# Probabilities of the first attention transposed in 32x32 blocks on VectorE, and another order of the tail

## The edit

The transposes of the first attention's probabilities leave TensorE. VectorE makes them instead, from SBUF to SBUF, in five instructions a step that transpose blocks of 32x32: one for the right 32 columns of every slot on all 128 partitions, two for the upper left blocks, and two that carry the lower left blocks (partitions 32 to 63 and 96 to 127) to the upper right. The lower left of the result is zero by the causal mask, and is set to zero once. ScalarE's 16 copies from PSUM fall away. The scores of a pair of sequences now lie in a slot of their own order. GpSimd's next normalization waits for VectorE's transposes instead of TensorE's. In the tail the order of instructions changes on all four engines.

```diff
 SLOT = 64
+BLOCK = 32
 ROWS = SLOT + S
...
-        t_ready, pt_ready = sem("t_ready"), sem("pt_ready")
+        blocks_done, pt_ready, pT_zero = sem("blocks_done"), sem("pt_ready"), sem("pT_zero")
...
                 if not first:
-                    pool.wait_ge(t_ready, s)
+                    pool.wait_ge(pt_ready, s)
...
-            def evac_pT(s):
-
-                act.wait_ge(t_ready, s + 1)
-                act.copy(pT[0:ROWS, :, 0:S],
-                         b_t[0:ROWS, :].rearrange("p (a m) -> p a m", m=SLOT)[:, :, 0:S]).then_inc(pt_ready, 1)
 
...
                         for m in (Q_, K_):
                             split_hi(m, qk_cols(m, 1), w_landed(m, 0))
-                    else:
-                        evac_pT(s - 1)
...
-            split_hi(K_, w1_cols, w_landed(K_, NG))
-            evac_pT(last + 2)
             evac_q2(0)
             exp(last + 3)
             evac_q2(1)
             evac_z_hi_unit(last + 2, 2)
-            evac_pT(last + 3)
             evac_z_hi_unit(last + 3, 3)
             exp2(0)
             place_values(0)
+            split_hi(K_, w1_cols, w_landed(K_, NG))
             act.wait_ge(q2_ready, 2)
             split_hi(V_, half(V_, 0), w_landed(V_, NG))
             split_hi(V_, half(V_, 1), w_landed(V_, NG))
...
             evac_pT2(0)
             evac_q2(2)
             evac_xT(3, x1)
+            place_values(4)
+            act.wait_ge(o_ready, NG * 4)
+            split_hi(O_, half(O_, 0), w_landed(O_, NG))
+            exp2(2)
             evac_z2(0)
-            place_values(4)
-            exp2(2)
+            evac_q2(3)
             place_values(5)
-            evac_q2(3)
+            split_hi(O_, half(O_, 1), w_landed(O_, NG))
+            evac_pT2(1)
             exp2(3)
-            evac_pT2(1)
             place_values(6)
             evac_z2(1)
+            evac_pT2(2)
             place_values(7)
-            evac_pT2(2)
+            evac_z2(2)
             exp2(4)
-            evac_z2(2)
+            exp2(5)
             evac_pT2(3)
-            exp2(5)
             evac_z2(3)
             evac_pT2(4)
             normalize(4)
-            exp2(6)
             evac_z2(4)
             evac_xT(4, x2)
-            evac_pT2(5)
-            act.wait_ge(o_ready, NG * 4)
-            split_hi(O_, half(O_, 0), w_landed(O_, NG))
...
+            def transposes(s, first=False):
+                dve.wait_ge(pn_ready, s + 1)
+                if first:
+                    for r in range(2):
+                        dve.memset(pT[SLOT * r + BLOCK:SLOT * (r + 1), :, 0:BLOCK], 0.0).then_inc(pT_zero, 1)
+                else:
+                    dve.wait_ge(z_ready, s * 2)
+                dve.transpose(pT[:, :, BLOCK:SLOT], probn[:, :, BLOCK:SLOT]).then_inc(blocks_done, 1)
+                for r in range(2):
+                    upper = slice(SLOT * r, SLOT * r + BLOCK)
+                    dve.transpose(pT[upper, :, 0:BLOCK], probn[upper, :, 0:BLOCK])
+                dve.wait_ge(blocks_done, s + 1)
+                for r in range(2):
+                    upper, lower = slice(SLOT * r, SLOT * r + BLOCK), slice(SLOT * r + BLOCK, SLOT * (r + 1))
+                    ins = dve.transpose(pT[upper, :, BLOCK:SLOT], probn[lower, :, 0:BLOCK])
+                ins.then_inc(pt_ready, 1)
+
             def evac_z_lo(s, i):
...
                     row_sums(s)
                     if not begin:
                         evac_z_lo(s - 1, (i - 1) % G)
+                    transposes(s, begin)
                     if begin:
...
             center(last)
             row_sums(last)
             evac_z_lo(last - 1, G - 1)
+            transposes(last)
             add_o(LAST - 1)
             center(last + 1)
             row_sums(last + 1)
             evac_z_lo_unit(last, 0)
+            transposes(last + 1)
             center(last + 2)
             evac_z_lo_unit(last + 1, 1)
             row_sums(last + 2)
+            transposes(last + 2)
 
             def moments(layer, j, added):
 
...
-                    dve.wait_ge(*((p2_zeroed, 1), (t_ready, NH))[p])
+                    dve.wait_ge(*((p2_zeroed, 1), (pt_ready, NH))[p])
...
             evac_xT(1, x1_low)
             center(last + 3)
             row_sums(last + 3)
+            transposes(last + 3)
             evac_z_lo_unit(last + 2, 2)
             max2(0)
             sub2(0)
...
             sums2(3)
             recip2(3)
             max2(5)
+            sub2(5)
             sums2(4)
             recip2(4)
-            sub2(5)
             second_sums(0)
             second_moments(0)
             max2(6)
             sub2(6)
             sums2(5)
             recip2(5)
+            max2(7)
+            evac_xT(4, x2)
+            sub2(7)
             sums2(6)
             recip2(6)
-            evac_xT(4, x2)
-            max2(7)
-            sub2(7)
             second_sums(1)
             second_moments(1)
+            sums2(7)
+            recip2(7)
             add_bias(0)
-            sums2(7)
             center_logits(0)
-            recip2(7)
+            expert_shares(0)
             evac_xT(5, x2)
-            expert_shares(0)
             weigh(0)
             second_sums(2)
             second_moments(2)
             add_bias(1)
...
-            def transposes(s):
-
-                pe.wait_ge(pn_ready, s + 1)
-                for t in range(4):
-                    mm = pe.transpose(b_t[0:ROWS, t * P:t * P + ROWS],
-                                      probn[0:ROWS, 2 * t:2 * t + 2, :].rearrange("p a m -> p (a m)")[:, 0:ROWS],
-                                      ident[0:ROWS, 0:ROWS])
-                mm.then_inc(t_ready, 1)
-
             def scores(s, first=False):
 
                 if not first:
                     pe.wait_ge(mask_done, s)
-                for t, c, r in ((t, c, r) for t in range(4) for c in range(2) for r in range(2)):
-                    b = 4 * t + 2 * r + c
+                for b in range(NB):
+                    pair, r = b // 2, b % 2
                     if b == 0:
                         pe.wait_ge(qk_evac, s * 4 + 2)
                     if b == NB // 2:
                         pe.wait_ge(qk_evac, s * 4 + 4)
                     cols = slice(b * S, (b + 1) * S)
-                    mm = pe.matmul(b_s[SLOT * r:SLOT * r + S, t * P + SLOT * c:t * P + SLOT * c + S],
+                    mm = pe.matmul(b_s[SLOT * r:SLOT * r + S, pair * SLOT:pair * SLOT + S],
                                    qT[:, cols], kT[:, cols], start=True, stop=True)
                 mm.then_inc(s_ready, 1)
 
...
                     if begin:
                         pe.wait_ge(consts, 7)
-                    else:
-                        transposes(s - 1)
                     scores(s, begin)
...
                     pe.wait_ge(mask_done, NH)
-                elif n == 1:
-                    pe.wait_ge(pt_ready, NH)
...
 
             last = LAST * G
             qk_unit(last, 0)
-            transposes(last - 1)
             scores(last)
             pv(last - 1, G - 1, LAST - 1)
             values(LAST)
             project(LAST - 1)
 
             qk_unit(last + 1, 1)
-            transposes(last)
             scores(last + 1)
             pv_unit(last, 0)
 
             qk_unit(last + 2, 2)
-            transposes(last + 1)
             scores(last + 2)
             pv_unit(last + 1, 1)
...
             transpose_x(0)
             transpose_x(1)
             scores(last + 3)
-            transposes(last + 2)
             queries(0)
             queries(1)
             pv_unit(last + 2, 2)
             scores2(0)
-            transposes(last + 3)
             latent_values(0)
             pv_unit(last + 3, 3)
             project_part(2, 0)
             scores2(1)
             project_part(2, 1)
+            project_part(3, 0)
             latent_values(1)
-            project_part(3, 0)
             latent_values(2)
             project_part(3, 1)
+            scores2(2)
+            transpose_x(2)
             latent_values(3)
+            transposes2(0)
             latent_values(4)
-            transpose_x(2)
-            scores2(2)
-            transposes2(0)
             queries(2)
             transpose_x(3)
             pv2(0)
             transposes2(1)
             scores2(4)
...
             out2(4, 1)
             transposes2(5)
             hidden(0)
-            pv2(5)
-            transposes2(6)
             pe.wait_ge(sub2_done, PAIRS)
             pe.wait_ge(w_lo[V_], 2 * NG + 2)
             ranks(0)
             pe.wait_ge(d_small, 48)
             logits(0)
+            pv2(5)
+            transposes2(6)
+            ranks(1)
             pv2(6)
-            ranks(1)
+            transposes2(7)
             transpose_x(5)
             out2(6, 2)
-            transposes2(7)
+            pv2(7)
             hidden(1)
+            ranks(2)
+            logits(1)
             transpose_av(0)
-            pv2(7)
-            ranks(2)
+            out2(7, 3)
```

(62 more changed lines are left out.)

## The program it belongs to

```python
q = jnp.einsum('bsd,hed->bhse', x, W_Q)
k = jnp.einsum('bsd,hed->bhse', x, W_K)
v = jnp.einsum('bsd,hed->bhse', x, W_V)
scores = jnp.einsum('bhse,bhme->bhsm', q, k) * scale
scores = jnp.where(causal, jnp.float32(-1000000000.0), scores)
pattern = jax.nn.softmax(scores, axis=-1)
z = jnp.einsum('bhsm,bhme->bhse', pattern, v)
out = jnp.einsum('bhse,hde->bsd', z, W_O)
...
x = _layernorm(x + _L0_attn_ref(x, ...), axis=-1)
x = _layernorm(x + _L0_xattn_ref(x, ctx_512, ...), axis=-1)
x = _layernorm(x + _L0_ffn_ref(x, ...), axis=-1)
```

## Where the time went without the edit

| | before |
|---|---|
| median of 3 runs | 284.6 us (283.91 to 284.96) |
| profiled execution | 285.32 us |
| its span | 283.6 us |
| TensorE matmul busy | 274.4 us (97%) |
| VectorE busy | 152.0 us (54%) |
| ScalarE busy | 150.0 us (53%) |
| GpSimd busy | 93.6 us (33%) |
| chain that ended last, share of TensorE | 90% |
| 64 transposes of the probabilities on TensorE (L1209) | 9.3 us busy, 267 ns each |
| 16 copies of them by ScalarE (L518) | 8.6 us busy, 537 ns each |
| granted clock of TensorE | 1.0 |

### Its profile

The page is one execution under the profiler, slowest core; times in us unless marked ns, Lnnn a source line. Parts: engine busy times, 40 slices in busy tenths (PEclk is TensorE's granted clock), DMA queues, the critical chain, the costliest instruction groups (busy, mean ns, idle before and its releaser), DMA issues.

```text
span 283.6 us, 8145 instructions
## 1 busy us (share of the span) xinstructions
PE 274.4 (97%) x3404; PEld 242.6 (86%) x3404; DVE 152.0 (54%) x316; ACT 150.0 (53%) x305; POOL 93.6 (33%) x114
## 2 busy tenths in 40 slices
PE   7989999999999999999999999999999998999993
PEld 3768999889999988999998899999898767889992
DVE  3565677711155441115554011555798999467675
ACT  3574676640267754035775403636569956753342
POOL 7514335610126621022662002412313674521003
PEclk9999999999999999999999999999999999999999
DMA  7822900440000161000014100200000000000012
GB/s 204 233 73 82 363 7 3 138 181 15 0 2 2 38 254 31 14 0 2 2 62 164 23 9 2 75 5 0 2 2 3 2 2 2 2 1 2 0 40 92
DMA packets 9459, 15.17 MB, mean 53 GB/s; under 512 B 3600, under 2 KB 6416, under 8 KB 9424
## 3 DMA queue, kind: packets, MB, share of 16 engines
q1 hardware_dynamic: 9280, 14.53, 15.9%
q10 hardware_dynamic: 144, 0.13, 0.1%
HBM read 12.82 MB, written 0.92 MB: 48 GB/s over the span
## 4 chain that ended last, share of the span: by engine, by line
PE 90%; DMA 3%; ACT 2%; DVE 1%; SPq 1%; issue 1%; POOL 0%; POOLq 0%
PE b_qk L1151 30%; PE b_vo L1151 29%; PE b_st L1225 5%; PE b_z L1242 5%; DMA raw<-weights 3%; PE b_st L1151 3%; PE b_st L1209 2%; PE b_z L1465 2%; PE b_qk L1423 2%; PE b_z L1258 2%; PE b_st L1434 2%; PE b_vo L1452 1%; PE b_vo L1391 1%; PE b_z L1151 1%; PE b_vo L1494 1%; PE b_qk L1417 1%
## 5 line engine op out<-in xcount | busy, mean ns | idle before, releaser
L513 ACT COPY qkT<-b_qk 128x448 f32<-128x448 f32 x64 | 34.0, 532 | 55.6 <-PE b_qk L1151 55.2
L396 POOL TENSOR_TENSOR w_l<-raw,w_h 128x256 fp32r<-128x256 f32 (+1 forms) x43 | 41.3, 976 | 48.6 <-ACT w_h L499 48.6
L1151 PE MATMUL b_qk<-xt_h,w_h 128*128 128x448 f32 x120 | 44.3, 369 | 0.0
L1151 PE MATMUL b_qk<-xt_l,w_h 128*128 128x448 f32 x120 | 43.6, 363 | 0.0
L1151 PE MATMUL b_qk<-xt_h,w_l 128*128 128x448 f32 x120 | 43.5, 363 | 0.0
L389 POOL TENSOR_TENSOR probs<-probs,rinv 120x448 f32<-120x448 f32 x16 | 15.1, 942 | 61.8 <-DVE rinv L833 61.8
L822 DVE TENSOR_TENSOR probs<-b_st,mask 120x448 f32<-120x448 f32 x16 | 10.0, 624 | 44.9 <-PE b_st L1225 44.9
L852 DVE TENSOR_TENSOR acc<-b_vo,acc 128x512 f32<-128x512 f32 (+1 forms) x16 | 10.0, 624 | 44.4 <-PE b_vo L1151 44.4
L1151 PE MATMUL b_vo<-w_h,z_h 128*128 128x256 f32 x112 | 31.7, 283 | 0.0
L1151 PE MATMUL b_vo<-w_h,z_l 128*128 128x256 f32 x112 | 31.3, 280 | 0.0
L1151 PE MATMUL b_vo<-w_l,z_h 128*128 128x256 f32 x112 | 31.3, 280 | 0.0
(11 more groups left out here) (182 smaller groups left out, 600.3 us busy)
## 6 DMA issues: line engine op xcount, KB each, us to landing
raw<-weights SPq DMA_DIRECT2D x17, 512.0 KB, 4.6
v<-v SPq DMA_DIRECT2D x56, 16.0 KB
acc<-x SPq DMA_DIRECT2D x1, 896.0 KB, 7.6
raw<-weights SPq DMA_DIRECT2D x2, 384.0 KB, 9.1
out<-acc SPq DMA_DIRECT2D x3, 256.0 KB, 2.2
ctx_raw<-ctxT SPq DMA_DIRECT2D x2, 238.0 KB, 8.8
xraw<-xT SPq DMA_DIRECT2D x2, 224.0 KB, 3.6
xraw<-xT SPq DMA_DIRECT2D x1, 448.0 KB, 5.1
```

The costliest lines, as they stand in the source:

```text
L396: pool.tensor_tensor(cols(w_l), cols(raw), cols(w_h).bitcast(F32), ALU.subtract).then_inc(w_lo[m], 1)
L513: act.copy(dst[:, (n // 2) * HALF:(n // 2 + 1) * HALF], b_qk[n % 2][:, 0:HALF]).then_inc(qk_evac, 1)
L1151: last = pe.matmul(out_, a, b, start=(start and n == 0), stop=(stop and n == len(steps) - 1), **kw)
```

## On the chip

Run time went up by 3.2%.

The changed kernel takes 293.41 us (292.1 to 295.07, four runs) against 284.26 us: a ratio of 1.032, 95% interval 1.027 to 1.038. It is slower by 9 us.

The account below looks back on a forecast made before the run. TensorE, 97% busy, was taken to bound the kernel. From 284.6 us: minus 2.8 (fourteen steps), plus 0.7 (first group), plus 1.8 (tail), minus 1.3 (wait near 227 us) gave 283.0 us, range 280.3 to 286.0.

Parts of the forecast that it names:

- five block transposes take about 2 us a step: VectorE, each step: five instructions of 256 columns at about 0.41 us each, estimated at 2 us a step.
- The strongest way to slower: VectorE, 203 to 242 us: transposes at twice 0.41 us delay the values' product over 1 us a step; ends near 295 us.
- in the first group VectorE falls behind by about 1 us a step: First group: VectorE has 1.04 us to spare, lags about 1 us a step; only the last values' product waits, plus 0.7 us.
- the tail loses a net 1.8 us: Tail: transposes delay the first norm and z's low half; last values' product at 206.3 instead of 204.41; net plus 1.8 us.
- the middle steps keep only 0.2 us each of the 0.70 us: Middle steps: scores' second half waits for ScalarE's last copy; 0.2 us a step gained, some 2.8 us over fourteen steps.
- the new order of the tail wins 1.3 us: Tail: the new order wins back most of TensorE's wait near 227 us, minus 1.3 us.

## Looking back

### Why the prediction missed the side

The kernel was forecast at 283.0 us, 1.6 us faster, and took 293.4 us, 9 us slower. The main cause of the measured outcome is VectorE's block transposes, 2.1 us a step, in the two places where VectorE has too little time to spare: the first group of heads (steps 0 to 3 of 16) and the tail. With that work left out and everything else of the change kept, the waits around it too, the kernel took 283.5 us; with the transposes of the first three and of the last three steps back on TensorE, 286.6 us. Stretches are counted below from mask to mask, the mask being VectorE's first operation on the scores of a step.

*That five block transposes take about 2 us a step, as an estimate from an operation of 256 columns.* Right: 0.45, twice 0.42 and twice 0.44 us, 2.1 us. The strongest way to slower that the prediction gave, transposes at twice the price, did not happen. The Trainium skill says of the block transpose that it is pipelined to one element per cycle and lane (Vector Engine (DVE) Microarchitecture Reference, section 3.8). The trace agrees, as far as one size can show it: 0.45 us for 128x256, beside the 0.42 us of an elementwise operation on 128x256.

*That in the first group VectorE falls behind by about 1 us a step, which only the last product with the values meets: plus 0.7 us.* This is the step that failed first. The lag was sized about right; what it holds up was not, and the 0.7 us were given without a working. From the mask of step 0 to the mask of step 4 the kernel took 45.63 us instead of 39.66, 6.0 us more. In steps 2 and 3 VectorE never idles ahead of a mask, and a step is as long as its work and its waits for the exponential, 9.0 us instead of 7.9. Every microsecond of lag is then paid by TensorE, in three ways that the prediction didn't follow. The transposes of step 0 stand ahead of VectorE's low halves of the latent context and of the weights for its keys, and the first product that needs them is late: the weights' low half starts 10.16 us behind the mask of step 0 instead of 8.31, and step 0 to step 1 takes 17.75 us instead of 16.06. A late mask makes a late exponential, which on ScalarE stands ahead of the next copies of queries and keys, and TensorE waited for those twice, 2.1 us in all. And the values of the next group wait until VectorE has spread the last keys, 1.1 us. Of the 6.0 us, 0.6 came back in the next step, because the mask of step 4 was later than TensorE was. The chain of waits of the changed kernel shows the second way, and TensorE's waits between 28 and 60 us the second and the third (us in total, times, longest):

```profile
37.76 2.46 DVE k L871 x4
40.22 0.54 DVE probs L810
...
40.79 0.63 DVE mx L812
...
41.44 0.64 DVE probs L814
...
42.10 0.02 ACT probs L518
...
42.59 0.51 ACT qkT L514
```

```profile
PE b_qk L1161 <- ACT qkT L514: 2.1, 2, 1.1
PE b_vo L1161 <- DVE k L871: 1.1, 1, 1.1
```

With the transposes of steps 0 to 2 back on TensorE this stretch took 41.7 us, and the kernel 289.9 us.

*That the tail loses a net 1.8 us to transposes ahead of the first norm and of the low half of z (z is the product with the values, split into two halves).* The mechanism was right, the size was not: the tail lost 4.9 us, 104.7 to 109.6. The term did not follow from its own numbers either: the last product with the values at 206.3 instead of 204.41 us, less 1.2 us saved on TensorE, is 0.7 us. The sum had counted 2 us of work for a set of transposes, but the last two sets also wait 1.05 us each, idle, for GpSimd's normalization, ahead of everything that VectorE has to do next. Of the 4.9 us, 3.25 were lost by the start of the last product with the values (28.76 us behind the mask of step 13 instead of 25.51). Then TensorE, which had been busy for only 0.09 of 2 us, was granted half its clock:

```profile
209.00:211.00 2.00, 0.09 (x5) 0.12 (x9) 1.96 (x5) 0.00 (x0) 0.00 (x0) 1.00 0.00 0
211.00:213.00 2.00, 2.00 (x69) 1.94 (x70) 1.90 (x3) 0.90 (x3) 0.00 (x0) 0.79 0.00 0
213.00:215.00 2.00, 2.00 (x13) 1.73 (x16) 2.00 (x3) 1.96 (x6) 0.00 (x0) 0.50 0.00 0
```

These are stretches of the changed kernel (the column before the last two is the granted clock; 0.50 is the 1.2 GHz level). Twelve products of the projection took 2.73 us there, 1.60 us before, and the first 20 products of the next scores 1.47 us instead of 1.07: 1.5 us for the clock. By the Trainium skill (TensorE: Matmul & The Clock Gate, "What's actually happening") TensorE's clock is 1.2 GHz by default and when it has idled, and activity releases it to 2.4 GHz. The trace agrees: 0.50 after the idle stretch. With the transposes of steps 13 to 15 back on TensorE the clock stayed at 1.00 in this stretch, the tail took 104.9 us, and the kernel 289.9 us.

*That the middle steps keep only 0.2 us each of the 0.70 us that the transposes took, because ScalarE's last copy comes onto the path.* The direction was right, and it was the reason that the forecast was not larger. The size was too high: from the mask of step 5 to that of step 9 the kernel won 0.3 us, 0.08 a step (49.27 to 48.96 us). The first of the three steps within a group closes to a hundredth, in us: before, the last product of the queries and keys was followed by the scores' first load after 0.71, now after 0.29 (0.42 won); the scores' loads reach the values' after 1.25 instead of 0.97 (0.28 lost to the copy); and the 24 products of queries and keys are spaced at 0.2065 instead of 0.200, 4.85 instead of 4.71 from the first to the last (0.14 lost). Won and lost cancel there. In the second and the third step the 24 products take 4.78 and 4.70 us, and the step 7.40 and 7.33: the spacing alone makes the three lengths. The copy's part was tested: with VectorE's work left out and no score waiting for the copy, every such step fell to 7.20 us and the kernel from 283.5 to 280.4 us. What widens the spacing stayed open; it was 0.2065 us in that run too, in all three steps, so neither VectorE's transposes nor the wait for the copy makes it.

*That the new order of the tail wins 1.3 us by taking away most of a wait of TensorE near 227 us.* It won nothing for the tail with TensorE's transposes: in the new order it took 104.9 us, in the old one 104.7. TensorE's waits there, both for copies of ScalarE, stayed: 0.48 us at 228.9 and 1.02 us at 234.8 us before, 0.46 and 1.03 us in the new order. With the block work left out, and so without the 1.2 us of TensorE's transposes either, the tail still took 104.9 us. With block transposes the new order's tail was 1.1 us shorter in the profiles, while the times, 293.4 and 294.3 us, have intervals that overlap.

### What to carry to other kernels

An engine that is idle half of the time on average may have nothing to spare in one stage: compare the added work with its idle time stage by stage, and where it is exceeded, take the whole excess of every step as lost rather than one wait, and follow the late result through the in-order queues of the engines behind it. Work that leaves the busiest engine gives back only what nothing else was hidden under; look for the copy or the load that ran beneath it. An instruction that must wait for another engine costs its queue the wait as well as its own time, so place it behind work that is ready.

### What the runs showed of the hardware

A block transpose took hardly less time with a quarter of the partitions: the one on 128 partitions and 256 columns took 0.446 us, those on 32 partitions and 256 columns 0.414 and 0.436 us. Four of the five instructions used a quarter of the partitions and took four fifths of the time. All five had 256 columns, so how the time goes with columns is not shown.

TensorE's transposes did not cost their 0.70 us even by themselves. Their first weight load started 0.01 us after the start of the last product of 128x448 (127.84 against 127.83), the scores' loads of 56 columns only 0.29 us after it (139.31 against 139.02, and 131.16 against 130.87 in the run with no wait for the copy). So removing the transposes saved 0.42 us at that place, before any wait (0.70 us less the 0.28 us by which the narrower loads start later). What holds the narrower loads back was not tested.
